# A graph kernel's adjacency blocks loaded in four runs per partition, and ScalarE's copy, code stores and base stores reordered

### What is the reference?

```python
T1 = adj @ x                                  # layer 0: three products with adj
T2 = 2 * (adj @ T1) - x
T3 = 2 * (adj @ T2) - T1
u_comm = adj @ XB - adj.sum(1) * XB           # layer 1: a fourth product
mask = adj != 0                               # layer 2: decay by rank in the row
rank = cumsum(mask, axis=1)
pos  = rank - (deg - min(deg, 100))
w    = mask * where(pos > 0, 0.5 ** (k - pos), 0)
out  = w @ support
agg  = einsum('ij,ijc->ic', adj / deg, log_ij)  # layer 3: hyperbolic distances
```

### What was edited?

On the host, each block of 128 partitions by 13312 bytes is stored as four blocks of 128 partitions by 3328 bytes. Every load of `a_blocks` reads a partition's row in four runs of 3328 bytes, which lie side by side in SBUF as before. On ScalarE, the copy of a product follows the first three pairs of its turn, where it followed all but the last three; stores of base codes follow the copy, where they came first, and that of job 6 comes one turn earlier.

```diff
+RUNS = 4
...
+        a_runs = slots[:, :].rearrange("p (s q w) -> p s q w", s=HB, q=RUNS)
+        a_rows = a_blocks.rearrange("b q p w -> b p q w")
...
-                sp.dma_start(a_flat[:, s], a_blocks[HB + s]).then_inc(ld[s], 16)
+                sp.dma_start(a_runs[:, s], a_rows[HB + s]).then_inc(ld[s], 16)
...
-                    sp.dma_start(a_flat[:, s], a_blocks[h * HB + s]).then_inc(ld[s], 16)
+                    sp.dma_start(a_runs[:, s], a_rows[h * HB + s]).then_inc(ld[s], 16)
...
-                src = a_blocks[0:FULL6 * STEP6].rearrange("(t b) p w -> t p b w", b=STEP6)
-                sp.dma_start(wide[:, t % 2].rearrange("p (b w) -> p b w", b=STEP6), src[t]).then_inc(ld6, 16)
+                src = a_blocks[0:FULL6 * STEP6].rearrange("(t b) q p w -> t p (b q) w", b=STEP6)
+                sp.dma_start(wide[:, t % 2].rearrange("p (b w) -> p b w", b=STEP6 * RUNS), src[t]).then_inc(ld6, 16)
...
-                if 3 <= n <= JOBS + 1:
+                store_codes(n, slice(0, 3))
+                to_sbuf(n, c, CHUNKS[c])
+                if 3 <= n <= JOBS:
                     store_base(n - 3)
+                if n == JOBS:
+                    store_base(n - 2)
                 if n == JOBS + 1:
-                    store_codes(n, slice(0, 2))
                     store_base(n - 2)
-                    store_codes(n, slice(2, -3))
-                else:
-                    store_codes(n, slice(None, -3))
-                to_sbuf(n, c, CHUNKS[c])
-                store_codes(n, slice(-3, None))
+                store_codes(n, slice(3, None))
...
-    a_blocks = np.ascontiguousarray(adj.reshape(P, NB, P, NB).transpose(1, 2, 3, 0)).reshape(NB, P, NB * P)
+    a_blocks = np.ascontiguousarray(adj.reshape(P, NB, P, NB).transpose(1, 2, 3, 0)).reshape(NB, P, RUNS, -1)
+    a_blocks = np.ascontiguousarray(a_blocks.transpose(0, 2, 1, 3))
```

More of the change, by code:

```diff
@@ L486, in _ @@
             load_codes(0, 1)
-            sp.dma_start(a_flat[:, SLOTS6 - 1], a_blocks[SLOTS6 - 1]).then_inc(ld[SLOTS6 - 1], 16)
+            sp.dma_start(a_runs[:, SLOTS6 - 1], a_rows[SLOTS6 - 1]).then_inc(ld[SLOTS6 - 1], 16)
             sp.wait_ge(prod, 8 * NC)
@@ L505, in _ @@
             sp.wait_ge(a_used, FULL6 - 1)
-            sp.dma_start(a_flat[:, 0:REST6, :] if FULL6 % 2 == 0 else a_flat[:, STEP6:STEP6 + REST6, :],
-                         a_blocks[FULL6 * STEP6:NB].rearrange("b p w -> p b w")).then_inc(ld6, 16)
+            first = 0 if FULL6 % 2 == 0 else STEP6
+            sp.dma_start(slots[:, first * SLOT:(first + REST6) * SLOT].rearrange("p (b w) -> p b w", b=REST6 * RUNS),
+                         a_blocks[FULL6 * STEP6:NB].rearrange("b q p w -> p (b q) w")).then_inc(ld6, 16)
             sp.wait_ge(ld6, 16 * (FULL6 - 1))
```

### What does the profiler show before the change?

How to read it: one execution, slowest core, us unless ns; L and a number is a source line. 1 busy time by engine, 2 the same in 40 slices (tenths; PEclk the granted TensorE clock), 3 DMA queues, 4 the chain that set the end, 5 groups by cost and what they waited for, 6 DMA issues and landing times.

```text
span 815.2 us, 9925 instructions
## 1 busy us (share of the span) xinstructions
PE 654.6 (80%) x3440; PEld 277.2 (34%) x3456; DVE 613.7 (75%) x1268; ACT 337.5 (41%) x380; POOL 148.1 (18%) x130
## 2 busy tenths in 40 slices
PE   5598885886959969698999967777179999998771
PEld 5233332333324433244444423333132332332230
DVE  0669999964758757885854778786867888888967
ACT  0100000034546534454542557754155555555352
POOL 0000000000000000000000000000038888786650
PEclk9989998898979979999999999999599999999995
DMA  8999960399542993727199996300001774474001
GB/s 328 426 426 425 426 254 2 124 407 385 205 163 77 396 424 148 296 76 278 34 416 425 424 424 253 136 1 1 5 1 32 305 314 187 189 316 168 0 1 44
DMA packets 33008, 182.29 MB, mean 224 GB/s; under 512 B 4539, under 2 KB 18811, under 8 KB 21243
## 3 DMA queue, kind: packets, MB, share of 16 engines
q1 hardware_dynamic: 16828, 170.12, 51.1%
q10 hardware_dynamic: 16128, 11.51, 4.3%
HBM read 169.26 MB, written 12.35 MB: 223 GB/s over the span
## 4 chain that ended last, share of the span: by engine, by line
PE 40%; DVE 33%; DMA 14%; issue 5%; ACT 5%; POOL 1%; ACTq 1%; DVEq 0%; POOLq 0%; SPq 0%
PE banks L628 12%; DVE banks L1267 11%; DMA codes<-work 10%; PE banks L796 9%; DVE slots L1369 4%; PE banks L838 4%; PE banks L839 4%; DMA codes<-cst 3%; DVE work L1317 2%; ACT work L948 2%; PE banks L753 2%; PE banks L760 2%; DVE slots L1634 1%; PE banks L611 1%; ACT cst L948 1%
## 5 line engine op out<-in xcount | busy, mean ns | idle before, releaser
L628 PE MATMUL banks<-slots,work 128*64 128x384 f32 (+1 forms) x1664 | 323.9, 543 | 14.0 <-issue 8.7
L599 POOL TENSOR_TENSOR slots<-slots 128x512 f32<-128x512 f32 (+1 forms) x126 | 147.9, 1204 | 641.4 <-DVE slots L1634 641.3
L628 PEld LDWEIGHTS banks<-slots,work 128*64 128x64 f32 x1664 | 120.0, 144 | 185.3 <-issue 175.2
L1317 DVE SCALAR_TENSOR_TENSOR work<-slots,work 128x384 uint8<-128x384 f32 (+1 forms) x205 | 121.0, 590 | 55.9 <-ACT work L948 21.1
L1068 ACT ACTIVATE slots<-banks,cols 128x1024 f32<-128x1024 f32 (+1 forms) x91 | 95.7, 1054 | 87.0 <-PE banks L839 68.9
L1267 DVE SCALAR_TENSOR_TENSOR banks<-slots,banks 128x768 f32<-128x768 f32 (+1 forms) x96 | 98.7, 1028 | 3.3
L796 PE MATMUL banks<-slots,work 128*64 128x512 f32 (+1 forms) x364 | 93.1, 592 | 1.4 <-POOL slots L599 1.4
L948 ACT ACTIVATE work<-work,cols 128x768 uint8<-128x768 uint8 (+1 forms) x60 | 60.1, 1002 | 60.9 <-DMA codes<-work 28.3
L929 ACT COPY work<-banks 128x384 f32<-128x384 f32 (+1 forms) x32 | 16.2, 506 | 147.4 <-PE banks L628 64.2
L986 ACT ACTIVATE slots<-slots,cols 128x1152 uint16<-128x1152 uint8 x54 | 64.8, 1248 | 28.1 <-PE banks L760 28.1
L1634 DVE SCALAR_TENSOR_TENSOR slots<-slots,banks 128x1024 f32<-128x1024 f32 (+1 forms) x63 | 71.3, 1139 | 6.3 <-ACT slots L1068 5.5
(11 more groups left out here) (182 smaller groups left out, 509.9 us busy)
## 6 DMA issues: line engine op xcount, KB each, us to landing
slots<-a_blocks SPq DMA_DIRECT2D x73, 1664.0 KB, 17.1
slots<-a_blocks SPq DMA_DIRECT2D x4, 6656.0 KB, 18.9
slots<-codes SPq DMA_DIRECT2D x6, 672.0 KB, 18.5
codes<-work ACTq DMA_DIRECT2D x41, 96.0 KB, 7.8
slots<-codes SPq DMA_DIRECT2D x6, 624.0 KB, 14.2
codes<-cst ACTq DMA_DIRECT2D x37, 96.0 KB, 9.0
slots<-a_blocks SPq DMA_DIRECT2D x1, 3328.0 KB, 11.7
codes<-work ACTq DMA_DIRECT2D x19, 128.0 KB, 1.7
```

The lines of the kernel that those rows point to most:

```text
L599: pool.tensor_tensor(s, s, a6(t % 2, 2 * h + u, cnt), ALU.mult).then_inc(mul_p, 1)
L628: last = pe.matmul(banks[side * D:(side + 1) * D, c % 2, 0:cnt * P], operand[:, order[at], :], a_slot[:, s0:s0 + cnt, order[at], :], start ...
L1317: dve.scalar_tensor_tensor(split(counts[pair % 3][:, u * w:(u + 1) * w], cnt), a_slot[:, s0:s0 + cnt, NB - 1 - (2 * i + u), :], 0.0, split ...
```

### How long did it take before?

| what | before |
|---|---|
| median of three (lowest to highest) | 813.18 us (813.07 to 816.93) |
| profiled execution, and its span | 817.02 us, 815.2 us |
| 0 to 47 us: TensorE, VectorE, ScalarE busy; moved | 29.61, 15.18, 3.50 us; 384 GB/s |
| 47 to 160 us | 90.75, 109.31, 4.05 us; 264 GB/s |
| 160 to 265 us | 84.18, 67.76, 53.08 us; 253 GB/s |
| 265 to 370 us | 88.76, 80.16, 49.53 us; 260 GB/s |
| 370 to 420 us | 47.33, 32.01, 25.53 us; 228 GB/s |
| 420 to 500 us | 68.60, 53.57, 40.60 us; 424 GB/s |
| 500 to 815 us | 245.39, 255.67, 161.25 us; 112 GB/s |

### What was expected?

The prediction took the chain of waits among TensorE, VectorE and ScalarE between 160 and 420 us as the bound: 813 - 32 (shorter waits) + 4 (more load packets) = 785 us, range 766 to 806.

### Did it help?

The kernel now needs 3.6% less time.

| kernel | median (lowest to highest) | ratio to before, 95% interval |
|---|---|---|
| before | 813.12 us (810.49 to 816.93) | 1 |
| after the change | 783.34 us (781.63 to 787.32) | 0.9637 [0.9581, 0.9693] |

The profiled execution after took 784.85 us, its span is 783.0 us. Where the time came from is read first from when three lines ran. Their views, kernel after: duration in ns (least, median, most), then the first and the last start in us; L1270 is the row sums, L1320 the counts and L757 the first product of layer 2.

The account below looks back on a forecast made before the run.

Parts of the forecast that it names:

- Where, and the main cause: 160 to 420 us: no engine is full; TensorE, VectorE and ScalarE wait in one chain, ScalarE 48 us for stores.
- The sum: 160 to 420 us: the waits form one chain, limited by TensorE's 40 us to give; 32 us taken as gain.
- The landing of a store: Code stores, 160 to 420 us: four shorter runs cut a 96 KB store's landing from 7.8 to about 3.2 us.
- The return to a stage: ScalarE, 160 to 420 us: it returns to the same of three stages in 4 us; landings would fit under that.
- The copy moved ahead: 160 to 420 us: the earlier copy of a product takes from TensorE's 33 us wait for it; no separate size.
- The price of more packets: Load-bound first 47 us and parts of 420 to 500 us: 7 ns fixed per packet, about 4%, costs 4 us.
- The rival: Queues share by bytes: landings stay 8 us, short runs cost a tenth in 47 and 80 us stretches; 825 us; slower 0.11.

### Why the prediction held in time, and which of its steps failed

The forecast was 785 us (766 to 806), the time 783.34.

**Where, and the main cause: right.** The forecast put the bound between 160 and 420 us, in the ring of ScalarE, VectorE and TensorE, with ScalarE's waits for its code stores at the head: it turns a pair of counts into codes in one of several stages (buffers) and can't write a stage again before its store has landed. There the gain is: from the last row sum to the last count the kernel takes 211.5 us in place of 247.1. The cause of the whole gain is the layout: with four runs per partition alone the kernel took 782.25 us against 811.66, and ScalarE's waits for code stores fell from 48.3 us to 3.1. With the same short loads but three stages for codes in place of six, those waits came back to 50.4 us and the time to 805.46.

**How the stores were held up.** The traces list every DMA packet with its queue, size and start; a store is 128 packets, and a load packet is one run of a row. Where loads and stores are both waiting, the two queues take turns one packet each: in the kernel before, 280 to 296 us, 488 load packets and 500 store packets of data. So the length of a load packet sets how fast stores leave. While loads run and two or more stores are under way, one store leaves in 4.0 us with one run, 2.4 with two and 1.4 with four, and ScalarE at its fastest issues one in 1.39 us. With long runs the stores queue behind each other, and the longest landing, 20.9 us, was that of a store with five ahead of it; with four runs they leave about as fast as they come. Run length and place in DRAM changed together in the new layout; the turns of the packets are what ties the gain to the length.

**The sum: near, in part by luck.** The forecast took 32 us from the stretch of the counts, out of 40 that TensorE sat idle; it gave 35.6. But TensorE's idle time in that stretch fell by 23 us only, from 39.7 to 16.7. The other 12.5 us are busy time, 207.4 us before and 194.8 after (a few of it may be matmul records that a trace lacks, 1107 against 1097). TensorE's mean granted clock there is 0.91 of full speed before and 0.97 after: it was at 1.2 GHz in place of 2.4 for some 44 us before and 14 us after. The forecast had no term for that.

**The landing of a store: wrong in size.** The step took turns packet by packet, and that is what the packets do. But it put the whole 6.1 us by which a store's median landing passes that of a store without loads down to the turns, one and a half load packets for each of 8 store packets on a DMA engine, and got 3.2 us with four runs. Measured are 5.5 and 6.3 us. The part that it lacked is a later start: beside loads, a store with none ahead of it starts its first packet 3.5 to 3.6 us after its issue, with one, two, four and eight runs alike, against 0.83 us without loads; what that start waits for isn't shown. Only the spread of its packets shrinks, from 4.3 us to 2.3, 1.6 and 1.1. The step also took one store at a time and left out the queue of stores, and the median hides that: 7.8 and 9.0 us with one run, 8.1 and 8.6 with two, 5.8 and 5.9 with four, 4.9 and 5.0 with eight (the last with ScalarE's new order), and with the new order alone, at one run, 5.3 and 8.8 without any gain. What goes with the time is the longest landing: 20.9, 14.7, 7.2 and 7.5 us. The Trainium skill, "DMA: Bandwidth & Descriptors", section "Queues, rings and completion order", says that each DMA engine takes turns between queues by whole packets, several descriptors each. The trace agrees on the turns, but here each turn of a load is one run of a row, 488 against 500 packets, and not several.

**The return to a stage: wrong, and it hid the first error.** The step said that a landing must fit into about 4 us, three stages. In the stretch ScalarE uses six, and pairs that wait for nothing start 1.39 us apart (191.97, 193.36, 194.75 in the run with the new order alone), so it comes back after about 8.3 us. Landings of up to 7.2 us fit into that, those of 9 to 21 us didn't. Had the step been true, landings of 5.5 us would have kept ScalarE waiting: with three stages the kernel lost 23 us of the gain. That the two errors offset each other is luck.

**The copy moved ahead: wrong.** The step let the earlier copy take from TensorE's 33 us of waiting for it. With the new order alone the kernel took 814.62 us, ratio 1.0031 [1.0002, 1.006], and TensorE still waited 28.1 us; with the layout alone it waited 6.9. The wait for the copy was the wait for the stores, passed on: three pairs, each about 3 us behind its stage, stood before the copy.

**The price of more packets: near in size, wrong in its law.** The forecast had 4% on a load and about 4 us on the path, from a fixed time for each packet. Saturated slices of the profile fell from 425 to 404 GB/s, 5%. The last row sum starts 1.7 us later, and of the 35.6 us gained behind it 32.2 are left in the span, so 3.4 us were given back in all: 1.7 there and 1.7 after the last count. That this is the packets' price isn't shown; with the layout alone the row sums end 0.7 us later, and with two runs no later. And it isn't a fixed time for each packet: two runs move 418 GB/s, eight about 403, no less than four.

**The rival: refuted.** It had the queues share by bytes, so that landings stay at 8 us, while each short run costs a tenth, and 825 us. None of it came: the packets above alternate one for one, though one of a load has 13312 bytes and one of a store 768.

### What carries over to other kernels?

When small stores share the DMA engines with bulk loads, look at their longest landing, not the median, and hold it against the time until the buffer is wanted again. Then compare how fast stores are issued with how fast they leave beside the loads: here one in 1.39 us against one in 4.0. Shorter runs in the bulk transfers cured that. More buffers weren't tried with long runs; an estimate from these two rates is that they only put the wait off for as long as stores come faster than they leave. Here cutting rows of 13312 bytes into four bought 29 us for 5% of the load rate, and cutting further bought nothing, since stores already left about as fast as they came. Before a copy is moved ahead of other work, see what the work ahead of it waits for: a wait passed on to the third engine goes when the first one goes.

### What did the runs show that I had not expected?

The load rate doesn't fall with the number of packets alone: saturated slices move 425 GB/s with packets of 13312 bytes, 418 with 6656, 404 with 3328 and again about 403 with 1664. The Trainium skill, "Perfetto Trace Analysis", section "What 'DMA-bound' means", holds that large descriptors matter for a kernel bound by its DMA engines; in the saturated slices this case agrees by those 5%, and in the stretch that set the time the shorter ones won.

A median landing can stand still while the time moves by 18 us: from one run to two the 96 KB stores' medians are 7.8 and 9.0, then 8.1 and 8.6 us, and the kernel goes from 812 to 793 us as the longest falls from 20.9 to 14.7 us.
